# One head group in four of the narrow cross attention: maxima subtracted by VectorE, exponentials of four heads in one ScalarE operation

**Profile.** One profiled execution on the slowest core, in us unless ns is written; L12 is line 12 of the kernel. 1 busy time (PEld: TensorE's weight loads), 2 busy tenths in 40 slices (PEclk: granted clock), 3 DMA queues, 4 the chain that ended last, 5 costly groups with the idle time before them and its releaser, 6 DMA issues. The chain is left out here.

```text
span 684.8 us, 14254 instructions
## 1 busy us (share of the span) xinstructions
PE 631.6 (92%) x4394; PEld 455.6 (67%) x4394; DVE 460.2 (67%) x1263; ACT 441.0 (64%) x1471; POOL 227.6 (33%) x394
## 2 busy tenths in 40 slices
PE   3889999979899999999967999998799989999998
PEld 1667677656466666767744788776466647776688
DVE  3788888978565665769988898898488811122133
ACT  1679999874566665669754999998277764333400
POOL 2325545420131322224655777773032200000000
PEclk9999999999999999999998999999599999999999
DMA  5500000001374755541200000000200001102002
GB/s 150 158 1 2 2 1 1 2 2 34 81 177 104 175 135 136 136 98 40 76 1 1 2 2 1 2 2 2 92 2 1 2 15 32 32 31 60 17 0 62
DMA packets 56240, 32.06 MB, mean 47 GB/s; under 512 B 2290, under 2 KB 54507, under 8 KB 56171
## 3 DMA queue, kind: packets, MB, share of 16 engines
q1 hardware_dynamic: 55451, 30.69, 17.5%
q10 hardware_dynamic: 720, 0.52, 0.3%
HBM read 20.07 MB, written 11.14 MB: 46 GB/s over the span
## 5 line engine op out<-in xcount | busy, mean ns | idle before, releaser
L1595 POOL TENSOR_TENSOR wide_prob<-wide_prob,wide_rec 128x385 f32<-128x385 f32 (+1 forms) x48 | 42.4, 884 | 127.3 <-DVE wide_rec L1392 127.3
L2204 DVE TENSOR_TENSOR eo<-ex_pE,b 64x512 f32 (+1 forms) x32 | 22.0, 689 | 90.3 <-PE ex_pE L2171 90.1
L877 ACT ACTIVATE self_prob<-self_pS,self_mx 128x128 f32<-128x128 f32 x256 | 73.6, 384 | 12.6 <-DVE self_mx L783 10.9
L2187 ACT ACTIVATE ex_hT<-ex_pH,ex_b 128x512 f32<-128x512 f32 x64 | 42.0, 687 | 57.9 <-DVE ex_b L2197 41.4
L1652 ACT ACTIVATE wide_prob<-bank,wide_mx 128x77 f32<-128x77 f32 x256 | 60.9, 354 | 15.3 <-DVE wide_mx L1385 15.3
L600 ACT ACTIVATE cross_prob<-bank,cross_mx 128x77 f32<-128x77 f32 x256 | 62.9, 349 | 4.4 <-DVE cross_mx L524 4.2
L2171 PEld LDWEIGHTS ex_pE<-w,ex_hT 128*128 128x128 f32 x512 | 58.3, 192 | 3.3 <-issue 3.3
L2171 PE MATMUL ex_pE<-w,ex_hT 128*128 128x128 f32 x512 | 58.3, 275 | 0.0
L2160 PE MATMUL ex_pH<-slotsT,w 128*128 (+1 forms) x128 | 56.2, 593 | 1.1 <-DVE slotsT L2060 1.1
L783 DVE TENSOR_REDUCE self_mx<-self_pS 128x4 f32<-128x512 f32 x64 | 43.8, 685 | 17.8 <-PE self_pS L686 17.7
L531 DVE SCALAR_TENSOR_TENSOR cross_p<-bank,cross_p 77x512 f16<-77x512 f32 x64 | 43.6, 682 | 9.5 <-ACT cross_p L607 9.3
(11 more groups left out here) (251 smaller groups left out, 1584.7 us busy)
## 6 DMA issues: line engine op xcount, KB each, us to landing
wide_mixed<-wide_mixed_hbm SPq DMA_DIRECT2D x16, 576.0 KB, 4.3
wide_mixed_hbm<-wide_made SPq DMA_DIRECT2D x10, 512.0 KB
w<-in_L_ffn_w_dram SPq DMA_DIRECT2D x16, 256.0 KB, 2.9
wide_mixed_hbm<-wide_made SPq DMA_DIRECT2D x6, 384.0 KB
x<-in_x_dram SPq DMA_DIRECT2D x4, 256.0 KB, 3.4
out_dram<-cb_res SPq DMA_DIRECT2D x4, 256.0 KB, 2.3
wide_mixed_hbm<-wide_made SPq DMA_DIRECT2D x6, 128.0 KB
wide_mixed_hbm<-wide_made SPq DMA_DIRECT2D x7, 104.0 KB
```

Of the source, the lines that this page charges most:

```text
L877: ins = act.activation(prob[:, g, i, :], SC(v)[:, i, :], ACT.Exp, bias=mx[:, g, i:i + 1])
```

**Starting point.**

| what | before |
|---|---|
| time, median of 3 runs | 685.4 us (684.16 to 686.34) |
| the profiled execution's own time | 686.64 us |
| its span | 684.8 us |
| PE busy | 631.6 us (92%) |
| DVE busy | 460.2 us (67%) |
| ACT busy | 441.0 us (64%) |
| POOL busy | 227.6 us (33%) |
| exponentials of this stage (L600), 256 operations | 62.9 us, 349 ns each |
| maxima of this stage (L524), first and last start | 372.4 and 474.3 us |

**Reference program.**

```python
q = (queries @ Wq + bq).reshape(B, L, N_HEADS, HEAD_DIM).transpose(0, 2, 1, 3)
k = (keys @ Wk + bk).reshape(B, S, N_HEADS, HEAD_DIM).transpose(0, 2, 1, 3)
v = (values @ Wv + bv).reshape(B, S, N_HEADS, HEAD_DIM).transpose(0, 2, 1, 3)
scores = jnp.einsum('bhld,bhsd->bhls', q, k) * SCALE
weights = jax.nn.softmax(scores, axis=-1)
out = jnp.einsum('bhls,bhsd->bhld', weights, v)
```

**Patch.** For the second of the four groups of each batch row (`v % NG == LESS`, LESS = 1), VectorE adds the negated maxima to the scores of four heads and writes the result to `prob` in SBUF, right after the reduction that makes them. ScalarE then takes the exponential of that tile in place, in one operation of 128x308 in place of four of 128x77. A new semaphore `less` passes the tile on. The other three groups are as before.

```diff
+    LESS = 1
...
                     dve.tensor_reduce(mx[:, v % 2, :], SC(v), AX.X, ALU.max, negate=True).then_inc(s.mx, 1)
+                    if v % NG == LESS:
+                        wait(dve, s.mx, v + 1)
+                        wait(dve, s.pt, v - 3)
+                        dve.tensor_tensor(prob[:, v % NG, :, :], SC(v), mx[:, v % 2, :].unsqueeze(2).broadcast_to([128, HG, K]),
+                                          ALU.add).then_inc(s.less, 1)
...
             def expo(v):
                 if group(v):
+                    if v % NG == LESS:
+                        wait(act, s.less, v // NG + 1)
+                        act.activation(prob[:, LESS, :, :], prob[:, LESS, :, :], ACT.Exp).then_inc(s.ex, 1)
+                        return
                     wait(act, s.mx, v + 1)
                     wait(act, s.pt, v - 3)
```

More of the change, by code:

```diff
@@ L367, in cross_attention @@
 def cross_attention(nc, ctx, m, gated):
-    s = Sems(nc, ctx, "cross", "xn xt xtc proj q km vp vf vx sc mx ex pt pt1 ptc pv red nrm ot otc y res xb")
+    s = Sems(nc, ctx, "cross", "xn xt xtc proj q km vp vf vx sc mx less ex pt pt1 ptc pv red nrm ot otc y res xb")
     K = C2
```

**Predicted.** A loop between VectorE and ScalarE was taken to set each turn; plus 1.4 us in plain turns and 3.2 in row-scale turns made 4.6, of which 3.9 were taken, giving 689.3 us, range 684.8 to 692.2.

**Effect.** Slower: a run takes 0.77% more time than it did.

The changed kernel takes 690.33 us (median of 5 runs, 689.13 to 695.35), the kernel before 685.26 us beside it (684.16 to 686.34): a ratio of 1.0077, with a 95% interval of 1.0044 to 1.011. The change makes the kernel slower by about 5 us.

What follows compares the result with a forecast made beforehand.

Steps and rivals of the forecast that it cites:

- ScalarE is relieved: Second group's exponentials: one operation on 308 elements instead of four exponentials was to save ScalarE 0.45 us a turn.
- VectorE pays: The added subtraction of 308 elements was to cost VectorE 0.5 us, with the wait for its own maxima.
- the third group's maxima come late: Subtraction stands before the third group's maxima; ScalarE's saving is spent waiting for them, and VectorE's 0.5 us delays the loop.
- the normalisation would be held longer: VectorE's normalisation, already 0.60 us while GpSimd makes masks, may be held longer when moved later; no size given.
- The predicted sum: Over the narrow cross attention: 1.4 us in plain turns plus 3.2 in turns with row scales, 4.6 us; 3.9 taken.
- Plain turns: Seven turns without row scales: plus 0.2 us each, 1.4 us together.
- The turns with row scales: Seven turns where VectorE has no slack: plus 0.45 us each, 3.2 us together.
- The way to the other side: Normalisation unstretched, slack absorbs subtraction: plain turns gain 0.17 us, scale turns lose nothing, near 683; faster by over 0.3%: 0.12.
- The loop: VectorE and ScalarE set a turn: last group's remainder waits 0.22 us for ScalarE, next first exponentials 0.24 us for VectorE.

**Why the prediction was right, and where its terms were off.**

**The cause.** The change made the kernel slower, 690.33 us against 685.26, because VectorE's new subtraction, 0.5 us in each of 16 rows, stands ahead of the normalisation of the next row and of the third group's maxima, and because the normalisation and the small scale operations that follow it are held by GpSimd's mask products: the normalisation of every plain turn ended 0.08 to 0.09 us behind the end of a product, and took 0.75 us (0.60 before the change, 0.34 with short products). In the profiled executions the stage grew by 4.74 us. Of these, 3.16 lie in the turns that also carry row scales, where VectorE was busy 12.99 of 13 us before the change and has no slack. The subtraction alone, with ScalarE's four exponentials kept, took 688.82 us and made the plain turns exactly as long as the whole change did (45.56 us for seven), so ScalarE's saving was lost there; ScalarE's single exponential alone, with no subtraction, made the kernel faster, 681.57 us. With the mask products cut to one head in four, which takes the holds away, the change turned from a loss of 5 us into a gain of 3.2 us (685.41 to 682.19 us), and the turns with row scales lost nothing. The whole change moved behind the normalisation (to the third head group) took 685.17 us and not 690.33. The loss is not one of TensorE's clock: at the same mean granted clock, 0.982, four executions of the kernel before took 683.29 to 684.30 us and one of the changed kernel 689.13.

**Right:** the prediction said that ScalarE is relieved by about 0.45 us a turn (measured 0.48: 0.35 us for the single operation, 0.83 for four), that VectorE pays about 0.5 us (0.48 us long, 0.51 with the wait), that the third group's maxima come late and ScalarE spends its saving waiting for them (0.46 us idle there after the change, none before), and that the normalisation would be held longer (0.75 us, 0.60 before). The predicted 689.3 us and its range of 684.8 to 692.2 stand against 690.33. The predicted sum was 4.6 us, of which 3.9 were taken because some might fall into idle time; the stage grew by 4.74 us.

**Off in size:**
- Plain turns were put at +0.2 us each, 1.4 together; they grew by 0.07 each, 0.49 together. The prediction had ScalarE reach the third group's maxima with little to spare; before the change they stood ready about 0.5 us before ScalarE came to them (at 433.29, and it came at 433.78). That slack took up most of VectorE's 0.58 us, and the third group's exponentials came only about 0.1 us later within the turn.
- The turns with row scales were put at +0.45 us in seven equal turns, 3.2 together. The sum is 3.16 us, but not by that reasoning: turns 3 and 4 lost 0.83 and 0.85, turns 13 and 14 lost 0.66 each, turn 12 lost 0.13, and turns 15 and 16 lost 0.01 and 0.02. In turns 12 and 15 the shift took one small operation out of a hold: it had taken 0.68 and 0.66 us and now took 0.16 and 0.15. Not the row scales alone, but subtraction and held operations together make the loss.
- The first two turns had no term, and they took 1.50 us longer in the profiled execution. About 0.5 us of that came with the subtraction alone; about 1 us goes with TensorE at 1.2 GHz for longer (about 7 us, and 3 before), whose cause is open. The end of the stage gave 0.41 us back. That the sum came so near is in part luck, these terms making up for each other.
- The way to the other side, a kernel that gets faster because slack takes up the subtraction, was priced at a gain of 0.17 us per plain turn and none elsewhere, and said to end near 683 us. Seven times 0.17 are 1.2 us, which give 684.2 us. Where the subtraction found slack, the plain turns gained 0.30 us (change moved to the third group) and 0.35 us (mask products cut, against the kernel before with the same cut).
- The loop was told with a wait of 0.22 us in the last group's remainder. That wait stands at the end of the turn, but in the program's order the remainder there is the one of the turn's first group; the loop between the engines stays the same.

**The hold.** The Trainium skill's page "SBUF — State Buffer", section "Who interferes with whom", says that VectorE and GpSimd share a pair of SBUF ports as an exclusive lock for a whole instruction, that a VectorE instruction with two SBUF inputs contends for it with a GpSimd instruction that reads SBUF, as does a `tensor_scalar` in a two-port mode, and that one with at most one SBUF input outside those modes does not. The trace agrees: the normalisation, a `TENSOR_SCALAR` between SBUF tiles, took 0.34 us with short mask products and 0.75 with long ones, an operation on 8 elements 0.16 and 0.68 us, while the subtraction, with its scores from PSUM and only the maxima from SBUF, took 478 to 480 ns in all 16 instances.

**What to carry to other kernels.**

When work moves to another engine, ask not only how busy that engine is but where in its order the new operation stands: the same change cost 5 us of the kernel ahead of the normalisation and nothing that can be told one group later, where VectorE had waited. A saved half microsecond on one engine is worth nothing if the operation that it must next wait for is made later by the same amount. And before VectorE operations between SBUF tiles are shifted, see what GpSimd does at that moment: here the normalisation of every plain turn ended 0.08 to 0.09 us behind the end of a mask product.

**What was not expected of the hardware.**

TensorE's busy share misled: at 12.72 of 13 us busy it looked like a limit for plain turns at about 6.3 us (12.72/13 of 6.42), yet with ScalarE's single exponential alone they ran in 5.93 us. TensorE's records overlap and their ends are modelled, so that share was no bound here.

A hold by GpSimd can be free or dear without changing its length: with the mask products cut to one head in four the plain turns of the kernel before stayed at 6.42 us, and those of the changed kernel went from 6.49 to 6.07 us.

One exponential over 128x308 took 0.44 us from PSUM and 0.47 us from SBUF, so reading the subtracted tile from SBUF was no gain in itself.
